# Value products of even and odd source blocks on the two halves of TensorE's columns, in the dense attention stages of a graph network

## The diff under test

The value product of source block b now writes PSUM partitions 0 to 63 when b is even and 64 to 127 when b is odd, each half a sum of its own. `go` copies all 128 partitions, and `turn_back` is a product with two stacked 64x64 identities (`twice`) in place of a transpose, which adds the halves while it turns. `twice` is made once in each layer by two small copies on VectorE.

```diff
-        ots = sb("ots", [D, 2, P])
+        ots, twice = sb("ots", [P, 2, P]), sb("twice", [P, D])
...
                 for b in range(4 * g, min(4 * g + 4, SB)):
                     k = min(P, NS - b * P)
-                    mm = pe.matmul(m.bank[6][0:D, 0:P], d.v[0:k, b, :], pt[0:k, j % 2, b * P:(b + 1) * P],
-                                   start=(b == 0), stop=(b == SB - 1))
+                    half = slice(b % 2 * D, (b % 2 + 1) * D)
+                    mm = pe.matmul(m.bank[6][half, 0:P], d.v[0:k, b, :], pt[0:k, j % 2, b * P:(b + 1) * P],
+                                   start=(b < 2), stop=(b >= SB - 2))
...
-                pe.transpose(m.bank[7][:, 0:D], ots[:, j % 2, :], m.ident[0:D, 0:D]).then_inc(back, 1)
+                if j == 0:
+                    pe.wait_ge(twice_made, 2)
+                pe.matmul(m.bank[7][:, 0:D], ots[:, j % 2, :], twice[:, :], start=True, stop=True).then_inc(back, 1)
...
-                dve.tensor_copy(ots[:, j % 2, :], m.bank[6][0:D, 0:P]).then_inc(gone, 1)
-
+                dve.tensor_copy(ots[:, j % 2, :], m.bank[6][:, 0:P]).then_inc(gone, 1)
+
+            for h in range(2):
+                half = slice(h * D, (h + 1) * D)
+                dve.tensor_copy(twice[half, :], m.ident[half, half]).then_inc(twice_made, 1)
```

More of the change, by code:

```diff
@@ L1692, in attend @@
         gone, back, out = sem("gone"), sem("back"), sem("out")
-        sloped, leaky = sem("sloped"), sem("leaky")
+        sloped, leaky, twice_made = sem("sloped"), sem("leaky"), sem("twice_made")
         block = ctx.enter_context(nc.Block())
```

## The program it belongs to

```python
score = jnp.sum(q[dst] * k[src], axis=-1) * scale
m = jax.lax.stop_gradient(jax.ops.segment_max(score, dst, num_segments=n))
e = jnp.exp(score - m[dst])
denom = jax.ops.segment_sum(e, dst, num_segments=n)
alpha = e / denom[dst]
out = jax.ops.segment_sum(alpha[:, None] * v[src], dst, num_segments=n)
return out + (x @ Ws.T + bs)
```

## Where the time went without the edit

| quantity | value |
|---|---|
| time of the profiled execution | 5021.52 us |
| its span | 5019.4 us |
| granted TensorE clock, mean over the span | 0.731 of full speed |
| PE busy | 3040.1 us (61%) |
| DVE busy | 3091.3 us (62%) |
| ACT busy | 1462.1 us (29%) |
| value products (L1755), records, PE busy | 3750, 522.7 us |
| turns (L1746), records, PE busy | 1875, 332.7 us |
| first and last start of L1755 | 786.4 and 2013.0 us |

### One profiled run, no edit

The page is one execution under the profiler, slowest core; times in us unless marked ns, Lnnn a source line. Parts: engine busy times, 40 slices in busy tenths (PEclk is TensorE's granted clock), DMA queues, the critical chain, the costliest instruction groups (busy, mean ns, idle before and its releaser), DMA issues. The chain is left out here.

```text
span 5019.4 us, 76248 instructions
## 1 busy us (share of the span) xinstructions
PE 3040.1 (61%) x17712; PEld 2096.2 (42%) x17713; DVE 3091.3 (62%) x6808; ACT 1462.1 (29%) x3642; POOL 2134.7 (43%) x2053
## 2 busy tenths in 40 slices
PE   1466665767999999346464645375355545555542
PEld 0111124555666666235454545332244334443332
DVE  4799975554343343455565656677576767766668
ACT  0157732333444344100000000050233333333333
POOL 1146622110000000377777777103666656666640
PEclk9977776877899899555555555588577777777776
DMA  3012213220431332244444444307776666666660
GB/s 82 25 67 99 102 42 129 90 98 7 151 120 53 129 118 76 73 106 110 105 109 105 108 105 100 30 1 295 240 220 208 212 185 200 211 208 211 210 157 7
DMA packets 374087, 615.24 MB, mean 123 GB/s; under 512 B 154392, under 2 KB 299454, under 8 KB 360898
## 3 DMA queue, kind: packets, MB, share of 16 engines
q1 hardware_dynamic: 305730, 405.94, 24.3%
q0 software_dynamic: 68096, 206.45, 16.2%
HBM read 388.38 MB, written 80.72 MB: 93 GB/s over the span
## 5 line engine op out<-in xcount | busy, mean ns | idle before, releaser
L662 POOL DMA_INDIRECT c_g<-table,c_stage x1664 | 1714.8, 1031 | 741.4 <-issue 469.2
L716 PE MATMUL bank<-c_parts,c_oh_n 128*128 x4992 | 408.7, 237 | 512.3 <-ACT c_raw L797 244.2
L716 PEld LDWEIGHTS bank<-c_parts,c_oh_n 128*128 128x128 bf16 x4992 | 332.8, 115 | 639.6 <-issue 607.1
L730 PE MATMUL bank<-c_wp,skip 128*128 128x264 f32 x1664 | 534.1, 476 | 40.2 <-DVE c_wp L932 37.7
L1755 PE MATMUL bank<-a_pt,d_v 128*64 128x128 f32 (+1 forms) x3750 | 522.7, 287 | 0.0
L1435 PE MATMUL bank<-ct_oh 128*128 128x392 bf16 x1200 | 351.9, 423 | 192.9 <-DVE ct_oh L1407 111.3
L1755 PEld LDWEIGHTS bank<-a_pt,d_v 128*64 128x64 f32 (+1 forms) x3750 | 415.6, 141 | 103.1 <-issue 76.3
L1407 DVE TENSOR_SCALAR ct_oh<-ct_iota_b,gr_k 128x392 bf16<-128x392 f16 x1200 | 438.4, 432 | 16.0 <-PE bank L1435 5.8
L730 PE MATMUL bank<-c_wp,c_oh_e 128*128 128x72 f32 x1664 | 382.8, 425 | 75.9 <-DVE c_wp L932 67.6
L730 PEld LDWEIGHTS bank<-c_wp,skip 128*128 128x128 f32 x1664 | 372.8, 235 | 133.7 <-issue 34.8
L1746 PE MATMUL bank<-ident,a_sm 128*128 128x128 f32 x1875 | 332.7, 301 | 144.0 <-DVE a_pt L1848 115.1
(11 more groups left out here) (517 smaller groups left out, 4144.5 us busy)
## 6 DMA issues: line engine op xcount, KB each, us to landing
a_lg<-logc SPq DMA_DIRECT2D x75, 1568.0 KB, 6.6
c_keep<-c_g SPq DMA_DIRECT2D x208, 528.0 KB, 4.4
logc<-ct_out SPq DMA_DIRECT2D x200, 196.0 KB, 1.9
table<-p_rb SPq DMA_DIRECT2D x25, 1364.0 KB, 4.7
c_keep<-c_g SPq DMA_DIRECT2D x104, 288.0 KB, 3.4
c_dlw<-flat_dl SPq DMA_DIRECT2D x52, 512.0 KB, 5.0
c_g<-table,c_stage POOLq DMA_INDIRECT x1664
c_dlw<-flat_dl SPq DMA_DIRECT2D x104, 256.0 KB
```

What stands on the lines that cost most here:

```text
L662: pool.indirect_dma_start(g[:, s, j, :], None, m.table[l], bass.IndirectOffsetOnAxis(ap=stage[:, k // RING % 2, at:at + 1], axis=0))\
L716: mm = pe.matmul(m.bank[k % 2][:, j * Q:(j + 1) * Q], oh_n[:, k % SLOTS, j * P:(j + 1) * P], parts[:, bass.ds(bs[j // GU], 1), part, :], s ...
L730: mm = pe.matmul(sums(k, j // GU), oh_e[:, k % 2, j, :], wp[:, k % 2, j, :], start=(j % GU == 0), stop=(j % GU == GU - 1))
```

## Measured

The kernel now needs 3.0% less time.

With the change the kernel takes 4869.94 us, the median of 4 runs (4856.94 to 4880.16), against 5022.53 us before (4 runs, 5011.66 to 5025.1). The ratio is 0.9699, with a 95% interval of 0.9683 to 0.9715: 3.0% faster, 152.6 us between the medians.

A forecast was written before the change was run, and what follows sets the result against it. The prediction took TensorE to bound layers 1 and 2 and a ring with VectorE's second copy to bound layer 0. Gains of 100 us and 25 us summed to 125 us, giving 4900 us, range 4835 to 4985.

The forecast's parts named there:

- TensorE bounds layers 1 and 2: Layers 1 and 2: PE is busy 385.43 of 400 us, ACT and DVE under 172; a target block takes 13.56 us.
- Products at 0.60 to 0.65 of their time: Value products, layers 1 and 2: overlap on column halves cuts 6.4 us to about 4.0, 2.4 less for each target block.
- Turning the sum back costs 0.1 us a block more: Turning back in each target block: two records instead of one, about 0.1 us added.
- About 0.3 us a block comes back as waiting for ScalarE: Layers 1 and 2: with PE faster, last groups wait for ScalarE's ordered copies and exponentials, losing about 0.3 us a block.
- 100 were forecast: Layers 1 and 2: 2.0 us left on each of 50 target blocks, 100 us gained.
- Layer 0 is a ring in which TensorE waits for VectorE's second copy, and only the part behind the wait shrinks: Layer 0: VectorE's long operations hold the second copy, PE waits 4.67 us, and only PE's work afterwards shrinks.
- Layer 0 gives 1 us a block, 25 us, limited by ScalarE's exponentials: Layer 0, after PE's wait: gain limited by ScalarE's exponentials, taken as 1 us for each of 25 blocks, 25 us.
- The forecast's strongest rival: Value products: column halves do not overlap, leaving 75 times 0.1 us for turning back and a little switching; 5035 us.
- The sum of 125 us: Whole kernel: 100 us from layers 1 and 2 plus 25 us from layer 0, giving 4900 us.

## Afterwards

### Why the prediction was right, and where its terms were off

**The gain is the overlap of value products on two halves of TensorE's columns.** The forecast was 4900 us in a range of 4835 to 4985, faster with a chance of 0.82; measured were 4869.94 against 5022.53 us. With all products put back on one half and the rest of the change kept, the kernel took 5036.35 us, so nothing else in the change brings time. Eight records of the products, which are four source blocks, fell from 1.02 to 0.59 us. With no sum carried from product to product, on one half, it took 5029.25 us, so the two separate sums aren't the reason either.

**TensorE bounds layers 1 and 2.** Held: it is busy 385 of 400 us in the window from 1250 to 1650 before and after, and a target block fell from 13.56 to 11.33 us. The Trainium skill, in "TensorEngine Tiling (Array Packing)", Overview, gives up to 2x for a stationary side of at most 64 columns. By this case's traces it is 1.73 for a group of eight records (1.02 to 0.59 us); in the middle of a group twice as many records touch a tenth of a microsecond (8 instead of 4).

**Products at 0.60 to 0.65 of their time**, by analogy to the score products, which already overlapped on the two halves of the rows. Held: the products of a block take 3.79 us instead of 6.33, which is 0.60, at the good end.

**Turning the sum back costs 0.1 us a block more.** Too small for layers 1 and 2: 0.32 us. About 0.11 is the second record: with all products on one half and turning back still a product, a block took 13.67 us instead of 13.56. The other 0.21 came with 128 rows instead of 64. In layer 0 it cost nothing: the stretch that holds it took 8.00 us before and 8.01 after.

**About 0.3 us a block comes back as waiting for ScalarE.** It did not: TensorE is busy 100 of 100 us inside layer 1 (1270 to 1370), and ScalarE waited for TensorE in this block, up to 1.68 us. ScalarE is busy 57 of 100 us there; its copies stay ahead in the fixed order. Together layers 1 and 2 gained 113 us (last store of layer 0 to last store of layer 2, 805.6 to 692.5) where 100 were forecast.

**Layer 0 is a ring in which TensorE waits for VectorE's second copy, and only the part behind the wait shrinks.** Held: from the end of a block's products to the end of that wait it takes 8.00 us before and 8.01 after.

**Layer 0 gives 1 us a block, 25 us, limited by ScalarE's exponentials.** This was the term that was mis-sized. It gave 46.4 us up to its last store; with the change in layers 1 and 2 alone the kernel took 4915.00 us, 45.1 more. ScalarE didn't limit it: TensorE's wait for it stayed at 0.39 us a block. Of the 50 product records of a block 42 stand behind the long wait, and by the times of the groups at the upper clock (1.02 to 0.59 us for eight, 2.25 to 1.43 for eighteen) they are worth 2.11 us. Periods fell from 17.07 to 15.8 and 14.9 us in turn, by 1.25 and 2.17 us. What is missing from 2.11 is the clock, which the forecast left out. TensorE comes out of the long wait at the lower level (granted clock 0.50), where the first eight product records took 1.90 us, and now take 1.05: 0.85 us gained instead of 0.43. But the next group then starts at the lower level too and takes 0.95 to 1.05 us, against 1.02 at the upper one before, and in one block of two the lower level lasts 6.1 us instead of 4.0, so that three turns take 3.12 us instead of 2.65. On balance the clock took back about 0.4 us a block.

**The forecast's strongest rival said that the halves would not overlap, because a product's two records stay in order on the same columns and weight loads hold the next product.** That two records on one half don't overlap more than before fits the runs; that they hold up the other half does not. With both even blocks ahead of both odd ones, so that four records on one half stand before the first on the other, eight records still took 0.60 us and the kernel 4877.46 us, and in the first tenth of a microsecond of a group two records run where before the change there is one. In program order the second half would have had to wait for three more records of the first, which start some 0.11 us apart. So each half works through its own line; this is inferred from the times and the program, as the profile doesn't name a record's half. The Trainium skill, "TensorE: Matmul & The Clock Gate", Part 3, The mechanism, says that matmuls start and end in program order; strict order of starts can't give this overlap, and here the measurement decides. The Trainium skill, "TensorEngine Tiling (Array Packing)", Key Properties, says that tiles operate independently; by that, this run agrees.

The sum of 125 us against 152.6 thus lacks about 21 us of layer 0 and 13 us of layers 1 and 2. Up to the last dense store 159.5 us were gained; some 7 us of that don't appear between the medians and are left open, as one profile of each kernel doesn't tell whether what follows the dense layers differs by chance.

### What to carry to other kernels

Where a product fills 64 columns or fewer of TensorE and TensorE sets the pace, send alternate products to different column halves (output partitions 0 to 63 and 64 to 127) and add the halves in a product that is needed anyway, such as a turn by two stacked identities. The order of the products within a group matters little. Price the change by the part of a block that TensorE's own work sets, and lower it only for a wait that the rows show: in layer 0 the forecast halved it for ScalarE, and the wait for ScalarE didn't grow (0.39 us before and after). At the lower clock a group gains twice as much (0.85 us instead of 0.43 here), but what follows may then run at the lower level too (6.1 us of it instead of 4.0 in one block of two), and here the gain was 1.25 and 2.17 us in turn, 1.71 in the mean, where the upper clock throughout would give 2.11.

### What the runs showed of the hardware

- Column halves take fp32 products from a line of instructions out of order with each other: four records for one half ahead of four for the other ran as densely (0.60 us) as alternating ones (0.59 us). The order is inferred from the times and the program.
- Chained additions into the same PSUM addresses cost a product nothing here: 1.02 us for eight records with the chain and without it.
- A group of eight records gained 1.73 and not 2. From its first record's start to its last record's start it fell from 0.82 to 0.39 us (1402.79 to 1403.61 before, 1357.35 to 1357.74 after). The step from there to the start of the next turn stayed at 0.20 us, and that is what keeps the ratio below 2.
- A weight load doesn't hold a product on the other column half: with either order, two product records run in the first tenth of a microsecond of a group, with four loads touching it.
